# Layer norm on GpSimd: subtract the mean and multiply by the inverse deviation, without a shift made on VectorE

**Profile.** How to read it: one execution, slowest core, us unless ns; L and a number is a source line. 1 busy time by engine, 2 the same in 40 slices (tenths; PEclk the granted TensorE clock), 3 DMA queues, 4 the chain that set the end, 5 groups by cost and what they waited for, 6 DMA issues and landing times. The chain is left out here.

```text
span 510.3 us, 10173 instructions
## 1 busy us (share of the span) xinstructions
PE 484.2 (95%) x3268; PEld 414.9 (81%) x3268; DVE 393.9 (77%) x914; ACT 369.1 (72%) x783; POOL 291.6 (57%) x390
## 2 busy tenths in 40 slices
PE   5999999889999899999999999789999999999994
PEld 4888888768777798998878777569988999989883
DVE  1478887876787878777776788588888998889884
ACT  1577877676657666666745645399999999999993
POOL 1246656662433323323223255756999999999866
PEclk9999999999999999999999999899999999999998
DMA  5611110000000000000000000001111122111102
GB/s 148 184 41 51 55 41 1 1 22 1 0 0 1 1 1 1 1 0 2 1 0 2 0 22 21 0 22 44 43 43 43 44 63 64 42 43 44 42 23 62
DMA packets 29972, 15.60 MB, mean 31 GB/s; under 512 B 960, under 2 KB 29920, under 8 KB 29920
## 3 DMA queue, kind: packets, MB, share of 16 engines
q1 hardware_dynamic: 29424, 14.62, 9.7%
q10 hardware_dynamic: 496, 0.34, 0.3%
HBM read 10.76 MB, written 4.19 MB: 29 GB/s over the span
## 5 line engine op out<-in xcount | busy, mean ns | idle before, releaser
L597 ACT ACTIVATE late<-bank,gate_bias 128x512 f32<-128x512 f32 (+1 forms) x252 | 143.4, 637 | 28.1 <-PE bank L982 25.2
L484 POOL TENSOR_TENSOR seq_lo<-late,seq_hi 128x512 fp32r<-128x512 f32 (+1 forms) x36 | 46.6, 1295 | 95.7 <-DVE seq_hi L767 94.7
L917 PE MATMUL bank<-seq_hi,wih_hi 128*128 128x512 f32 (+1 forms) x252 | 95.7, 380 | 1.6 <-ACT late L597 1.1
L922 PE MATMUL bank<-seq_lo,wih_hi 128*128 128x512 f32 (+1 forms) x252 | 93.7, 372 | 2.4 <-POOL seq_lo L503 2.4
L918 PE MATMUL bank<-seq_hi,wih_lo 128*128 128x512 f32 (+1 forms) x252 | 93.3, 370 | 0.0
L603 ACT ACTIVATE late<-late 128x512 f32<-128x512 f32 (+1 forms) x72 | 42.0, 583 | 71.0 <-DVE late L753 46.3
L484 POOL TENSOR_TENSOR state_lo<-late,state_hi 128x512 fp32r<-128x512 f32 (+1 forms) x36 | 43.9, 1219 | 72.2 <-DVE state_hi L767 72.2
L660 ACT ACTIVATE late<-late,neg_max 128x128 f32<-128x128 f32 x256 | 81.6, 395 | 2.1 <-DVE neg_max L873 0.8
L762 DVE SCALAR_TENSOR_TENSOR late<-late 128x512 f32<-128x512 f32 (+1 forms) x72 | 53.9, 748 | 31.6 <-ACT late L603 21.0
L749 DVE SCALAR_TENSOR_TENSOR late<-late 128x512 f32<-128x512 f32 (+1 forms) x72 | 69.6, 967 | 8.7 <-ACT late L597 8.6
L1115 PEld LDWEIGHTS bank<-early,late 128*128 128x128 f32 x512 | 63.3, 192 | 1.7 <-issue 0.2
(11 more groups left out here) (95 smaller groups left out, 985.3 us busy)
## 6 DMA issues: line engine op xcount, KB each, us to landing
early<-in_x SPq DMA_DIRECT2D x32, 256.0 KB, 2.7
out_x<-late SPq DMA_DIRECT2D x15, 256.0 KB, 2.2
early<-in_L_gnn_Wih SPq DMA_DIRECT2D x1, 768.0 KB, 4.9
early<-in_L_gnn_Whh SPq DMA_DIRECT2D x1, 768.0 KB, 7.1
early<-in_L_gnn_Wih SPq DMA_DIRECT2D x1, 256.0 KB, 3.1
wqkv<-in_L_gnn_W ACTq DMA_DIRECT2D x1, 192.0 KB, 4.5
out_x<-late SPq DMA_DIRECT2D x1, 192.0 KB, 2.0
w<-in_L_gnn_Wg ACTq DMA_DIRECT2D x1, 64.0 KB, 2.4
```

Source lines behind the costliest of these rows:

```text
L484: nc.gpsimd.tensor_tensor(lo, shaped(state[:, s.stream], s.p), hi.bitcast(F32), ALU.subtract).then_inc(state_lo_made, 1)
L597: nc.scalar.activation(gates[:, s.stream, gate, 0:COLS[s.p]], bank[:, gates_at(s, pair) + gate, 0:COLS[s.p]], ACT.Tanh, bias=gate_bias[:, ...
L917: nc.tensor.matmul(dst, hi, x_hi, start=start, stop=False)
L922: return nc.tensor.matmul(dst, hi, x_lo, start=False, stop=stop)
```

**Old kernel.**

- time, median of 3 runs: 512.0 us (511.57 to 512.8)
- the profiled execution's own time: 512.03 us
- its span in the profile: 510.3 us
- TensorE matmul busy: 484.2 us (95%)
- TensorE weight load busy: 414.9 us (81%)
- VectorE (DVE) busy: 393.9 us (77%)
- ScalarE (ACT) busy: 369.1 us (72%)
- GpSimd (POOL) busy: 291.6 us (57%)

**Computes.**

```python
def _layernorm(x, axis=-1, eps=1e-05):
    m = jnp.mean(x, axis=axis, keepdims=True)
    v = jnp.var(x, axis=axis, keepdims=True)
    return (x - m) / jnp.sqrt(v + eps)
...
    x = _layernorm(x + _L0_gnn_ref(x, adj, ...), axis=-1)   # graph convolutions, then LSTMs over windows of 1 to 4 nodes
    x = _layernorm(x + _L1_gnn_ref(x, W, adj), axis=-1)     # masked attention, 4 heads
```

**Modification.**

`normalize` takes the mean and the inverse deviation as its two operands, with subtract and multiply. VectorE no longer makes a shift, except for the first three graphs of the second norm's last group, which ScalarE reads. GpSimd waits for the inverse deviation instead of the shift. The wait that kept the statistics' buffers from being overwritten too early moves from the shift to the first `bn_aggr` of a group.

```diff
-        shift = sb("shift", [128, 2, 2, GB])
+        shift = sb("shift", [128, GB])
...
-        shift_made = [counter(f"shift_made_{norm}") for norm in "12"]
+        shift_made = sem("shift_made")
...
             def normalize(norm, g, dst, src, graphs):
                 for b in graphs:
-                    last = nc.gpsimd.tensor_scalar(dst[:, of(b)], src[:, of(b)], rstd[:, norm, g % 2, b:b + 1],
-                                                   shift[:, norm, g % 2, b:b + 1], ALU.mult, ALU.add)
+                    last = nc.gpsimd.tensor_scalar(dst[:, of(b)], src[:, of(b)], moments[:, norm, g % 2, b, 0:1],
+                                                   rstd[:, norm, g % 2, b:b + 1], ALU.subtract, ALU.mult)
                 return last
...
                 for g in group_at(n, 7):
-                    pool.wait_ge(shift_made[0], seen(g + 1))
+                    pool.wait_ge(rstd_made[0], seen(g + 1))
...
                 for g in group_at(n, 22):
                     if g < NG - 1:
-                        pool.wait_ge(shift_made[1], seen(g + 1))
+                        pool.wait_ge(rstd_made[1], seen(g + 1))
...
-            act.wait_ge(shift_made[1], seen(NG))
+            act.wait_ge(shift_made, 1)
...
             def moments_of(norm, g, b):
                 dve.wait_ge(bn_made[norm], seen(g * GB + b + 1))
+                if b == 0 and g >= 2:
+                    dve.wait_ge(out_made if norm else x1_made, seen(g - 1))
                 last = nc.vector.bn_aggr(moments[:, norm, g % 2, b], stats[:, norm, g % 2, b])
...
-            def shift_of(norm, g, graphs=slice(0, GB), later=0):
-                dve.wait_ge(rstd_made[norm], seen(g + later + 1))
-                if g >= 2:
-                    dve.wait_ge(out_made if norm else x1_made, seen(g - 1))
-                nc.vector.scalar_tensor_tensor(shift[:, norm, g % 2, graphs], moments[:, norm, g % 2, graphs, 0], -1.0,
-                                               rstd[:, norm, g % 2, graphs], ALU.mult, ALU.mult).then_inc(shift_made[norm], 1)
+            def shift_of_last(graphs):
+                dve.wait_ge(rstd_made[1], seen(NG))
+                nc.vector.scalar_tensor_tensor(shift[:, graphs], moments[:, 1, (NG - 1) % 2, graphs, 0], -1.0,
+                                               rstd[:, 1, (NG - 1) % 2, graphs], ALU.mult, ALU.mult).then_inc(shift_made, 1)
...
-                for g in group_at(n, 22):
-                    if g < NG - 1:
-                        shift_of(1, g)
                 for g in group_at(n, 20):
                     if g == NG - 1:
-                        shift_of(1, g, slice(0, GB - 1))
-                for g in group_at(n, 6):
-                    shift_of(0, g)
+                        shift_of_last(slice(0, GB - 1))
...
-                        shift_of(1, g, slice(GB - 1, GB), 1)
-                        dve.wait_ge(shift_made[1], seen(NG + 1))
+                        dve.wait_ge(rstd_made[1], seen(NG + 1))
                         dve.wait_ge(stored[g % 3], seen(16 * (g // 3)))
                         nc.vector.tensor_scalar(out_tile[:, g % 3, of(GB - 1)], y[:, g % 3, of(GB - 1)],
-                                                rstd[:, 1, g % 2, GB - 1:GB], shift[:, 1, g % 2, GB - 1:GB],
-                                                ALU.mult, ALU.add).then_inc(last_out, 1)
+                                                moments[:, 1, g % 2, GB - 1, 0:1], rstd[:, 1, g % 2, GB - 1:GB],
+                                                ALU.subtract, ALU.mult).then_inc(last_out, 1)
```

More of the change, by code:

```diff
@@ L709, in _ @@
                 last = nc.scalar.activation(out_tile[:, (NG - 1) % 3, of(b)], y[:, (NG - 1) % 3, of(b)], ACT.Identity,
-                                            bias=shift[:, 1, (NG - 1) % 2, b:b + 1], scale=rstd[:, 1, (NG - 1) % 2, b:b + 1])
+                                            bias=shift[:, b:b + 1], scale=rstd[:, 1, (NG - 1) % 2, b:b + 1])
             last.then_inc(last_three_out, 1)
```

**Outcome.** New time over old: 1.0744, so slower.

The changed kernel takes 550.52 us (median of 6 runs, 548.62 to 551.67), against 512.31 us (511.57 to 512.8) for the kernel before in the same comparison. The ratio is 1.0744, with a 95% interval of 1.0724 to 1.0765: the change costs 38.2 us, or 7.4%.

What follows compares the result with a forecast made beforehand. The prediction took TensorE to set the pace where the change acts, so only the edges could gain: 512.0 less 0.3 (0.2 at the LSTM handover, at most 0.1 after 494 us) is 511.7 us, with 8 in 10 between 510.6 and 512.7.

Steps and rivals of the forecast that it cites:

- I expect it to cost what it costs now, about 0.44 us: GpSimd's two-operation normalization pass, one for each graph: claimed to keep its cost of about 0.44 us (two in 0.88).
- The way to the other side: GpSimd's passes: subtract then multiply costs a tenth more, 0.35 us a group, about 514 us; slower by over 0.2%: chance 0.14.
- fewer shifts on VectorE buy nothing in the steady stretch: 400 to 450 us: TensorE busy throughout, so removing 31 small shift instructions from VectorE gains nothing if inputs come in time.
- the new wait ahead of the first `bn_aggr` of a group costs nothing: Steady stretch: the awaited normalization, two groups back, ends 1.41 us before the bn_aggr starts, so the wait costs nothing.
- the edges give some 0.3 us: LSTM handover, 0.2 us, and VectorE's short chain after 494 us, at most another 0.1: 0.3 us gained in all.
- At the handover from the LSTM, where the prediction took 0.2 us: GpSimd no longer waits 0.42 us for the shift; starting 0.4 us earlier gives between nothing and 0.4, taken as 0.2.

**Why the prediction was wrong.**

The main cause of the measured outcome: on GpSimd the two-operation tensor-scalar pass takes 0.793 us with a subtraction in it and 0.453 us with multiply and add, 124 times; GpSimd, busy for 47.63 of the 50 us from 400 to 450 in the kernel before, had almost no time to spare beside TensorE, and the kernel went from 512.31 to 550.52 us.

**The step that failed: "I expect it to cost what it costs now, about 0.44 us".** That is the cost of one graph's normalization on GpSimd, the pass that now subtracts and multiplies. The prediction took one two-operation pass for another, as the same instruction, shape and number of operands. No row of the kernel before had a subtraction in that instruction, so nothing there bore the step out. With the two operations put back to multiply and add in the changed kernel, and all else left as changed, a pass took 0.454 us and the kernel 513.2 us, beside 513.29 for the kernel before on that chip (ratio 0.9998, 0.9979 to 1.0017). With subtract and multiply put into the kernel before, and nothing else, a pass took 0.798 us and the kernel 551.45 us. With add then multiply a pass took 0.447 us and the kernel 514.26 us; with multiply then subtract, 0.795 us and 549.78 us. The subtraction is what is slow, and not the order, the operands or the waits.

**The way to the other side had the right mechanism and the wrong size.** This was the rival that the prediction named against itself: it let the subtraction cost a tenth more, 0.044 us a pass and 0.35 us a group of four graphs, and came to about 514 us. The 514 us don't follow from that sum, as 0.35 us a group is less than the half a us that it found to spare. The measured excess is 0.34 us a pass, nearly eight times as much, 2.72 us a group. Its frame held: TensorE was busy all of the 50 us from 400 to 450 and GpSimd 47.63 of them, so GpSimd could take up only about half a us a group. In the changed kernel TensorE's transposes of the normalized tile wait 18.2 us in all for the passes, and a group takes 13.59 us on the mean instead of 10.59.

**The spare time was used up, and TensorE's clock took more.** With the measured excess the same arithmetic gives 2.72 us less the 0.5 us to spare, 2.2 us more a group. In the attention part of the changed kernel the groups take 12.90 and about 14.27 us in turn. One group of the kernel before, then two neighbours of the changed kernel (time, busy PE, PEld, DVE, ACT and POOL, TensorE's granted clock, DMA):

```profile
430.66:441.25 10.59, 10.59 (x106) 9.53 (x109) 9.36 (x37) 9.79 (x26) 10.04 (x19) 1.00 0.17 51
```

```profile
422.44:435.34 12.90, 10.81 (x97) 9.71 (x93) 8.67 (x32) 9.67 (x26) 12.74 (x20) 0.94 0.14 42
435.34:449.61 14.27, 13.99 (x114) 12.35 (x113) 9.44 (x36) 10.09 (x27) 12.87 (x19) 0.82 0.13 38
```

In the shorter group GpSimd is busy for 12.74 of 12.90 us: it is full, and the group is 2.3 us longer than before, as the arithmetic says. Towards its end TensorE waits 2.09 us for the four passes of the first norm:

```profile
429.35 1.00 PE L1110 MATMUL bank<-early,late 128*128 128x64 f32 x8
...
433.46 0.84 PE L1069 MATMUL bank<-ident,early 128*128 128x128 f32 x4 [2.09 <-POOL early L527]
434.10 1.80 PE L1110 MATMUL bank<-early,late 128*128 128x64 f32 x8
```

After that wait the same eight matmuls take 1.80 us instead of 1.00: the granted clock is 0.50 from 434 to 440 us, the lower of its two levels (1.2 GHz). In the longer group TensorE, at the lower clock for its first part, is busy for 13.99 of 14.27 us, VectorE's attended tile comes late, and GpSimd stands idle for it, 1.2 us ahead of its residual additions. TensorE waits for GpSimd only 0.28 us in that group; from 442 us on its clock is 1.00 again, and the next group is a short one. So of the 3.0 us a group, 2.3 are GpSimd's longer work, and some 0.7 on the mean come from the slowed TensorE in every second group. This is read from the trace; no run held the clock up by itself. With multiply and then subtract the same two groups show (12.90 us at a clock of 0.94, 14.27 at 0.82). With multiply and add put back the clock from 400 to 450 us is 1.00 and TensorE busy all 50 us.

**The other steps.** Two held. That fewer shifts on VectorE buy nothing in the steady stretch: with multiply and add in the changed kernel, TensorE did 483 matmuls from 400 to 450 us, against 482 before. That the new wait ahead of the first `bn_aggr` of a group costs nothing: it was held up once, for 0.4 us, in the changed kernel, and never with multiply and add. That the edges give some 0.3 us can't be told: 513.2 against 513.29 us can't show so little. At the handover from the LSTM, where the prediction took 0.2 us, one profiled execution of each shows 0.14: from the start of GpSimd's power to its subtraction of the state it is 4.10 us in the kernel before and 3.96 with multiply and add in the changed one.

What stays open is why a subtraction is slower. It isn't so on every engine. VectorE applies the second norm to the last graph, and the change put the same subtraction there; its pass before and in the changed kernel (ns):

```profile
L896 DVE TENSOR_SCALAR late<-late,rstd,shift x1: 347/347/347, 507.4 to 507.4; 128x128 f32<-128x128 f32 x1
```

```profile
L891 DVE TENSOR_SCALAR late<-late,moments,rstd x1: 345/345/345, 545.8 to 545.8; 128x128 f32<-128x128 f32 x1
```

Nor does the excess show in another instruction of GpSimd. Three of its groups of instructions in the changed kernel, 397.25 to 495.8 us (busy us, mean ns):

```profile
L541 POOL TENSOR_TENSOR late<-late,early 128x128 f32<-128x128 f32 x28 | 12.8, 457 | 3.8 <-DVE late L854 3.7
L547 POOL TENSOR_TENSOR x1t_lo<-early,x1t_hi 128x512 fp32r<-128x512 f32 x8 | 10.2, 1276 | 0.0
L579 POOL TENSOR_TENSOR early<-seq_hi,seq_lo 128x512 f32<-128x512 f32 x7 | 9.0, 1283 | 0.0
```

L547 subtracts and L579 adds two tensors of the same size, in 1.276 and 1.283 us. The two differ in more than the operation: L547 writes another type, and L579 reorders its elements. But if the 0.34 us for 128 elements grew with the elements, 512 of them would cost an estimated 1.36 us more, and that is more than the whole of L547. An excess that doesn't grow isn't excluded by this. The Trainium skill's page "GPSIMD Engine Reference", section "Elementwise — side-by-side cycle accounting", tells that this engine runs elementwise work as a software loop, at about 2.6 cycles an element for tensor and tensor. The trace agrees: from 128 elements (L541, an addition) to 512 (L547) the time grows by 819 ns for 384 elements, 2.13 ns each, an estimated 2.6 cycles at the 1.2 GHz of the page's section "Specifications". That the loop for a tensor and two operands per partition is slower with a subtraction in it is a guess; no run here looks into the loop.

**What to carry to other kernels.**

On GpSimd, don't take the cost of one operation from another of the same instruction: time the very operation and form first, above all where the engine has little time to spare in the stretch. If a pass there needs x less a value per partition, and the negated value is at hand or cheap to make, add it: the pass took 0.45 us with an addition and 0.79 with a subtraction for 128 x 128. A kernel that makes the negated mean and adds it was not run here; with an addition in the changed kernel the time was that of the kernel before, and no better. A small instruction saved on an engine that has slack, as the shifts on VectorE, bought nothing measurable while another engine was full. And when an engine is made late, look at TensorE's clock behind it: after the wait of 2.09 us eight matmuls took 1.80 us instead of 1.00.

**What the hardware showed that wasn't expected.**

- GpSimd's two-operation tensor-scalar pass over 128 x 128 fp32: 0.454 us with multiply and add, 0.447 with add and multiply, 0.793 to 0.798 with subtract and multiply, 0.795 with multiply and subtract. VectorE's pass of the same shape took 0.347 us with multiply and add and 0.345 with subtract and multiply, once each.
- A subtraction of two tensors of 128 x 512 on GpSimd took 1.276 us, an addition 1.283 (with other types and orders of elements).
- GpSimd, busy for 47.63 of 50 us, turned 2.72 us more work a group into 3.0 us more time on the mean. In every second group it was 2.3 us; in the others, where TensorE's granted clock was 0.50 for some 6 us after a wait of 2.09 us, about 3.7.
